# An attention kernel's side work in halves and in other slots

## The edit

Each half of a projection, of the out-projection and of the turned sums becomes a call with a slot of its own; only the values' projection and the out-projection get two different slots. The normalising, the turning of the context, the out-projection, the residual, the norm and some evictions move to later slots. The cast that makes the first part of the maxima goes from VectorE to ScalarE; VectorE keeps the subtraction. GpSimd's eight sign DMAs move from before its first step to behind it, with a semaphore of their own for `only_first`; and a small exp at the start makes ScalarE load its table early. Cut to its core:

```diff
     AT = {
-    "pe_turn_sums": 1, "dve_normalise": (1, 2), "pe_turn_ctx": 3, "act_take_ctx": 4, "pe_project_out": 7,
-    "dve_residual": 8, "dve_norm": 7, "pool_rstd": 13, "dve_norm_out": (13, 14, 15), "pe_hidden": (10, 10, 11, 12),
-    "act_relu": (9, 9, 11, 11), "pe_ffn_out": (13, 13, 14, 14), "dve_ffn_residual": (14, 15),
-    "dve_max_parts": (8, 0), "pe_turn_max": (10, 2), "act_take_max": (10, 2),
+    "pe_turn_sums": (1, 1), "dve_normalise": (2, 3), "pe_turn_ctx": 5, "act_take_ctx": 6, "pe_project_out": (8, 9),
+    "dve_residual": 10, "dve_norm": 10, "pool_rstd": 12, "dve_norm_out": (14, 15, 15), "pe_hidden": (10, 10, 11, 12),
+    "act_relu": (10, 10, 11, 12), "pe_ffn_out": (13, 13, 14, 14), "dve_ffn_residual": (14, 15),
+    "act_max_hi": (8, 0), "dve_max_lo": (9, 1), "pe_turn_max": (10, 2), "act_take_max": (10, 2),
...
-    "pe_q": 4, "dve_take_q": 4, "act_part_q": 6, "pool_lo_q": 6, "pe_k": 6, "act_take_k": 7, "pool_lo_k": 8,
-    "act_k_first": (12, 4), "pe_v": 12, "act_take_v": 0, "act_x_hi": 14, "pool_x_lo": 14,
+    "pe_q": (4, 4), "dve_take_q": 5, "act_part_q": 6, "pool_lo_q": 6, "pe_k": (6, 6), "act_take_k": 7, "pool_lo_k": 8,
+    "act_k_first": (13, 4), "pe_v": (12, 13), "act_take_v": 0, "act_x_hi": 14, "pool_x_lo": 14,
...
-            def project(stationary, moving, done):
-                for m in range(HALVES):
-                    for i, (k, left, right) in enumerate(passes):
-                        last = mm(ps_a[:, m * TOKENS:(m + 1) * TOKENS], stationary[:, left, k, m * P:(m + 1) * P],
-                                  moving[:, right, k, :], start=(i == 0), stop=(i == len(passes) - 1))
-                last.then_inc(done, 1)
+            def project(stationary, moving, done, m):
+                for i, (k, left, right) in enumerate(passes):
+                    last = mm(ps_a[:, m * TOKENS:(m + 1) * TOKENS], stationary[:, left, k, m * P:(m + 1) * P],
+                              moving[:, right, k, :], start=(i == 0), stop=(i == len(passes) - 1))
+                if m == HALVES - 1:
+                    last.then_inc(done, 1)
...
-            def turn_sums(d):
-
-                reached(pe, sums_out, d, 2, 2)
-                reached(pe, d_done, d, 1, 1, back=1)
-                for q in range(HALVES):
-                    for g in range(GROUPS):
-                        last = nc.tensor.transpose(ps_d[q][:, g * P:(g + 1) * P],
-                                                   sums[:, g, q * P:(q + 1) * P], ident[:])
+            def turn_sums(d, q):
+
+                if q == 0:
+                    reached(pe, sums_out, d, 2, 2)
+                    reached(pe, d_done, d, 1, 1, back=1)
+                for g in range(GROUPS):
+                    last = nc.tensor.transpose(ps_d[q][:, g * P:(g + 1) * P], sums[:, g, q * P:(q + 1) * P], ident[:])
                 last.then_inc(sums_turned, 1)
...
-            def max_parts(c, j):
-                reached(dve, max_set, c, 2 * HEADS, 2 * BLOCK_SLOTS * (j + 1))
-                reached(dve, m_turned, c, BLOCKS, j)
-                apart(dve, dve_passed)
-                nc.vector.tensor_copy(mx_parts[:, :, :, 0], mx[c.p][:, :, j]).then_inc(max_hi, 1)
+            def set_max_lo(c, j):
                 reached(dve, max_hi, c, BLOCKS, j + 1)
                 nc.vector.tensor_tensor(mx_parts[:, :, :, 1], mx[c.p][:, :, j], mx_parts[:, :, :, 0].bitcast(F32),
                                         ALU.subtract).then_inc(max_lo, 1)
...
             def normalise(d, q):
-                reached(dve, sums_turned, d, 1, 1)
+                reached(dve, sums_turned, d, HALVES, q + 1)
...
+            def set_max_hi(c, j):
+                reached(act, max_set, c, 2 * HEADS, 2 * BLOCK_SLOTS * (j + 1))
+                reached(act, m_turned, c, BLOCKS, j)
+                nc.scalar.copy(mx_parts[:, :, :, 0], mx[c.p][:, :, j]).then_inc(max_hi, 1)
...
             act.wait_ge(const_set, CONSTS)
+            nc.scalar.activation(mx[0][:, 0, 0, 0], zero_col[:, 0:1].broadcast_to([P, BLOCK_PAIRS]), ACT.Exp).then_inc(table_set, 1)
+            act.wait_ge(table_set, 1)
             act.wait_ge(first_in, 16 * FIRST)
...
-            nc.gpsimd.dma_start(only_first[:], t["only_first"]).then_inc(signs_in, 16)
+            nc.gpsimd.dma_start(only_first[:], t["only_first"]).then_inc(only_in, 16)
             nc.gpsimd.dma_start(res[0][0:2 * 4 * BLOCK_PAIRS, 0], t["max_sign"]).then_inc(sign_in, 16)
-            pool.wait_ge(sign_in, 16)
-            nc.gpsimd.tensor_copy(max_sign[:], res[0][0:2 * 4 * BLOCK_PAIRS, 0]).then_inc(sign_set, 1)
...
+            def set_signs():
+                pool.wait_ge(sign_in, 16)
+                nc.gpsimd.tensor_copy(max_sign[:], res[0][0:2 * 4 * BLOCK_PAIRS, 0]).then_inc(sign_set, 1)
...
-            run_steps(pool, step, {2: load_late, 3: split_late})
+            run_steps(pool, step, {1: set_signs, 2: load_late, 3: split_late})
```

More of the change, by code:

```diff
@@ L260, in build @@
             sem("first_in"), sem("ident_in"), sem("signs_in"), sem("wo_in"), sem("sign_in"), sem("sign_set"))
+        only_in, table_set = sem("only_in"), sem("table_set")
         late_in, ffn_in = sem("late_in"), sem("ffn_in")
@@ L281, in build @@
         guess, rstd_set, pool_passed = sem("guess"), sem("rstd_set"), sem("pool_passed")
-        CONSTS, SIGNS = 6, 1 + 4 * BLOCKS
+        CONSTS, SIGNS = 6, 4 * BLOCKS
         FIRST, LATE = 4, 4 * (STAGES - 1) + 2 + 2
@@ new lines, in project_q, with project_k @@
+            def project_q(a, m):
+                if m == 0:
+                    if a.u_min == 0:
+                        pe.wait_ge(w_lo_first, 1)
+                    reached(pe, x_lo, a, 2, 1)
+                    reached(pe, some_set, a, 1, 1)
+                    reached(pe, m_out, a, BLOCKS, BLOCKS, back=2)
+                project(w[a.stage]["q"], xq_parts, q_mm, m)
+            def project_k(a, m):
+                if m == 0:
+                    if a.u_min == 0:
+                        pe.wait_ge(w_lo_first, 2)
+                    reached(pe, x_lo, a, 2, 2)
+                    reached(pe, q_out, a, HALVES, HALVES)
+                project(w[a.stage]["k"], xkv_parts if a.stage else xq_parts, k_mm, m)
@@ L444, in scores, with project_v @@
+            def project_v(a, m):
+                if m == 0:
+                    if a.u_min == 0:
+                        pe.wait_ge(w_lo_first, 3)
+                    reached(pe, k_out, a, HALVES, HALVES)
+                    reached(pe, m_out, a, BLOCKS, 1, back=1)
+                project(xkv_parts if a.stage else xq_parts, w[a.stage]["v"], v_mm, m)
             def scores(b, slot):
@@ L533, in turn_ctx, with project_out @@
                 last.then_inc(ctx_turned, 1)
-            def project_out(d):
-                reached(pe, ctx_out, d, HALVES, HALVES)
+            def project_out(d, m):
+                if m == 0:
+                    reached(pe, ctx_out, d, HALVES, HALVES)
                 w_out = wo[d.stage]
                 if d.stage < 2:
[L539 to L542, removed]
-                else:
[L545 to L554, removed]
+                    for k in range(HALVES):
+                        last = mm(ps_d[1][:, m * TOKENS:(m + 1) * TOKENS], w_out[:, k, m * P:(m + 1) * P],
+                                  ctx_feat[:, k, :], start=(k == 0), stop=(k == HALVES - 1))
+                else:
+                    if m == 0:
+                        landed(pe, res_ready, d, 16)
+                    for k in range(HALVES):
+                        mm(ps_d[1][:, m * WIDTH:(m + 1) * WIDTH], ctx_feat[:, k, m * P:(m + 1) * P],
+                           w_out[:, k, :], start=(k == 0), stop=False, skip_group_check=True)
+                    for k in range(HALVES):
+                        last = mm(ps_d[1][:, m * WIDTH + k * P:m * WIDTH + (k + 1) * P],
+                                  res[d.p][:, k, m * P:(m + 1) * P], ident[:], start=False,
+                                  stop=(k == HALVES - 1), skip_group_check=True)
+                if m == HALVES - 1:
+                    last.then_inc(o_mm, 1)
             def hidden(d, m2):
@@ L583, in step @@
                 for k in range(HEADS):
-                    if d.valid and k == AT["pe_turn_sums"]:
-                        turn_sums(d)
+                    for q in range(HALVES):
+                        if d.valid and k == AT["pe_turn_sums"][q]:
+                            turn_sums(d, q)
                     if a.valid and k == AT["pe_count"]:
@@ L590, in step @@
                             turn_max(of, j, a)
[L591 to L596, removed]
+                    for m in range(HALVES):
+                        if a.valid and k == AT["pe_q"][m]:
+                            project_q(a, m)
+                    for m in range(HALVES):
+                        if a.valid and k == AT["pe_k"][m]:
+                            project_k(a, m)
+                    for m in range(HALVES):
+                        if a.valid and k == AT["pe_v"][m]:
```

(36 more changed lines are left out.)

## What the kernel has to compute

```python
def _mha(xq, xkv, Wq, bq, Wk, bk, Wv, bv, Wo, bo, mask, h):
    q, k, v = ...                      # (x @ W + b), split into heads
    scores = einsum(q, k) / sqrt(dk)
    scores = where(mask, scores, -1e9)
    return softmax(scores) @ v ... @ Wo + bo
# stage 0
x = tgt + _mha(tgt, tgt, ...)
# stage 1
x = x + _mha(x, encoder_out, ...)
x = x + (relu(x @ W1 + b1) @ W2 + b2)
# stage 2, no biases
out = einsum('bsd,de->bse', concat, W_O) + residual
return (out - mu) * rsqrt(var + LN_EPS) * gamma + beta
```

## The kernel as it stood

| | before |
|---|---|
| median time of 3 | 799.27 us (798.78 to 799.95) |
| profiled execution | 799.16 us, span 797.4 us |
| mean granted TensorE clock | 0.976 of full |
| TensorE busy (PE) | 710.8 us, 89% of the span |
| VectorE busy (DVE) | 417.8 us, 52% |
| ScalarE busy (ACT) | 433.9 us, 54% |
| GpSimd busy (POOL) | 261.2 us, 33% |
| chain that ended last | PE 77%, DVE 10%, issue 6%, ACT 3% |

### Profiler output for the unedited kernel

One profiled execution on the slowest core, in us unless ns is written; L12 is line 12 of the kernel. 1 busy time (PEld: TensorE's weight loads), 2 busy tenths in 40 slices (PEclk: granted clock), 3 DMA queues, 4 the chain that ended last, 5 costly groups with the idle time before them and its releaser, 6 DMA issues.

```text
span 797.4 us, 16564 instructions
## 1 busy us (share of the span) xinstructions
PE 710.8 (89%) x5248; PEld 567.4 (71%) x5328; DVE 417.8 (52%) x1371; ACT 433.9 (54%) x810; POOL 261.2 (33%) x289
## 2 busy tenths in 40 slices
PE   1779998989999999999999999999997988888883
PEld 1667776777777788887888878878876765676652
DVE  2276555566666553534444444435257476575632
ACT  1347666666666664545454555555555564555550
POOL 5435527332434233131313131323225245242111
PEclk9999999999999999999999999999999999999995
DMA  3545544537544452323233242414243353334001
GB/s 104 99 102 125 169 110 94 110 93 207 132 110 96 105 122 54 89 55 87 53 86 79 81 107 55 120 56 114 61 114 80 103 140 73 107 74 81 24 28 39
DMA packets 83428, 74.53 MB, mean 93 GB/s; under 512 B 16048, under 2 KB 82480, under 8 KB 83360
## 3 DMA queue, kind: packets, MB, share of 16 engines
q1 hardware_dynamic: 79968, 68.19, 35.5%
q10 hardware_dynamic: 2272, 2.95, 1.3%
q0 software_dynamic: 1120, 2.53, 1.0%
HBM read 28.69 MB, written 6.29 MB: 44 GB/s over the span
## 4 chain that ended last, share of the span: by engine, by line
PE 77%; DVE 10%; issue 6%; ACT 3%; DMA 2%; POOL 2%; SPq 1%; DVEq 0%; ACTq 0%; POOLq 0%
PE ps_a L417 14%; PE ps_s L455 12%; PE ps_o L512 11%; PE ps_t L497 10%; PE ps_d L577 7%; PE ps_d L566 7%; DVE ps_s L667 4%; PE ps_d L541 4%; PE ps_t L493 3%; PE ps_d L523 3%; PE ps_d L548 2%; PE ps_d L531 2%; DVE mx L667 2%; DMA k_second<-k_parts 1%; PE ps_d L551 1%
## 5 line engine op out<-in xcount | busy, mean ns | idle before, releaser
L857 ACT ACTIVATE probs<-ps_t 128x512 f32<-128x512 f32 x384 | 226.0, 599 | 224.2 <-PE ps_t L497 223.6
L667 DVE CUSTOM_DVE_ANT_0 ps_s<-ps_s,bias 128x256 f32<-128x256 f32 x384 | 153.3, 452 | 151.6 <-PE ps_s L455 150.5
L661 DVE TENSOR_REDUCE mx<-ps_s 128x2 f32<-128x512 f32 x192 | 132.2, 689 | 97.2 <-PE ps_s L455 95.4
L455 PE MATMUL ps_s<-k_second,q_stack 96*128 96x256 f32 x384 | 94.0, 328 | 24.1 <-DVE mx L667 23.7
L497 PE MATMUL ps_t<-q_stack,k_first 100*128 100x256 f32 x384 | 115.1, 382 | 0.5 <-ACT probs L857 0.5
L512 PE MATMUL ps_o<-probs,v_c 128*32 128x256 f32 x1536 | 106.2, 395 | 0.9 <-ACT probs L857 0.9
L455 PEld LDWEIGHTS ps_s<-k_second,q_stack 96*128 96x128 f32 x384 | 61.3, 194 | 44.5 <-DVE mx L667 42.8
L455 PE MATMUL ps_s<-k_first,q_stack 96*128 96x256 f32 x384 | 87.8, 312 | 4.5 <-ACT k_first L833 3.7
L946 POOL TENSOR_TENSOR q_parts<-qf,q_parts 128x512 fp32r<-128x512 f32 x24 | 30.7, 1279 | 166.3 <-ACT q_parts L826 166.2
L497 PEld LDWEIGHTS ps_t<-q_stack,k_first 100*128 100x128 f32 x384 | 77.0, 201 | 5.2
L979 POOL COPY bias_c<-bias_a 128x512 bf16<-128x512 bf16 x24 | 14.6, 609 | 198.2 <-issue 121.2
(11 more groups left out here) (99 smaller groups left out, 1059.2 us busy)
## 6 DMA issues: line engine op xcount, KB each, us to landing
q_stack<-q_parts SPq DMA_DIRECT2D x144, 128.0 KB, 3.2
k_second<-k_parts SPq DMA_DIRECT2D x144, 128.0 KB, 3.5
x_wait<-res SPq DMA_DIRECT2D x16, 256.0 KB, 2.6
xq<-x_wait SPq DMA_DIRECT2D x16, 256.0 KB, 3.2
xkv<-in_ctx SPq DMA_DIRECT2D x16, 256.0 KB, 3.8
res<-x_wait SPq DMA_DIRECT2D x16, 256.0 KB, 2.7
raw<-in_mask SPq DMA_DIRECT2D x16, 256.0 KB, 3.9
xq<-in_x SPq DMA_DIRECT2D x16, 128.0 KB, 2.7
```

The lines of the kernel that those rows point to most:

```text
L455: last = mm(ps_s[slot % 2][:, q * TOKENS:(q + 1) * TOKENS], q_stack[j][b.p][0:STACK_ROWS, pair_of(slot), q * P:(q + 1) * P], k_stack[0:STA ...
L661: nc.vector.tensor_reduce(mx[b.p][:, :, place[0], place[1], place[2]], ps_s[slot % 2][:].rearrange("p (t q) -> p t q", t=HALVES), AXIS.X, ...
L667: nc.vector.tensor_tensor_reduce(at, at, bias[b.p][:, q], 1.0, -HUGE, ALU.add, ALU.max, mx[b.p][:, q, place[0], place[1], place[2]:place[2 ...
L857: nc.scalar.activation(probs[:, slot // 4 % 2, slot % 4], ps_t[slot % 2][:], ACT.Exp, scale=SCALE).then_inc(exp_done, 1)
```

## Expected

TensorE was taken to bound the kernel, busy for 710.8 of 797.4 us. Start, last stage, first stage and middle stage summed as 799.3 - 4 - 8 - 3 + 7 = 791 us, range 782 to 799.

## Timing with the edit

Run time went down by 2.6%.

| | before | after |
|---|---|---|
| median time of 4 | 799.61 us | 779.50 us (778.28 to 780.65) |
| ratio | | 0.974, interval 0.971 to 0.977 |
| profiled execution, span | 797.4 us | 776.5 us |
| TensorE busy | 710.8 us | 691.4 us |
| VectorE / ScalarE busy | 417.8 / 433.9 us | 413.1 / 441.0 us |

To see where the 20.9 us of span went, the two traces are cut at ScalarE's cast `q_parts<-qf`, which runs once in each of the 24 units. A step is the time from one cast to the next. The table shows one execution of each kernel; the four timed executions of the changed kernel lie within 2.4 us of one another, so a difference of some tenths in one stretch is not firm.

A forecast was written before the change was run, and what follows sets the result against it.

The forecast's parts named there:

- the last stage: Units with the norm: moving the norm to slot 10 and the cast off VectorE cuts TensorE's waits for maxima, -8 us.
- The start: GpSimd's eight small DMA issues move behind the first unit's work, so bias and first projection begin about 4.5 us earlier: -4.
- The first stage: The same casts leaving VectorE in the first stage take off 3 us.
- The middle stage: In eight units the hidden layer waits for the later residual in slot 10, 1.1 us each uncovered: +7 to +9, say +7.
- The query's eviction: The query projection's later eviction about breaks even, because its readers come a slot later too.
- a risk: Full hidden-layer wait, about 0.5 us in each of 24 units for the query's eviction, last stage giving only 4 us: 803 us.

## Review

### Why the prediction was right on the sign and wrong on the size

The forecast was 791 us (range 782 to 799), a gain of some 8 us; the kernel took 779.5 us, a gain of 20. One term, the last stage, was 17 us too small; the stages that lost time lost more than forecast, which hid a part of that.

**The main cause of the measured gain.** The last stage, the eight units with the norm, took 179.0 us instead of 203.7 us, and two of the moves did it: the norm from slot 7 to slot 10, and the cast of the maxima from VectorE to ScalarE. Made alone on the kernel before, these two took the last stage to 181.8 us; the norm's move alone gave 9.0 us of it and the cast's alone 13.6 us.

In a step before, TensorE idled in two stretches, for 1.29 and 0.56 us in slot 10 and for 0.63 us and more in slot 2. The norm's move alone took away the first and let the one in slot 2 grow to 1.44 us; 7.3 of its 9.0 us are idle time of TensorE, and the clock still fell in every steady step. The cast's move alone left 1.81 us in slot 10 and 0.43 us in slot 2; 9.8 of its 13.6 us are busy time of TensorE, whose clock fell in one of the four steady steps instead of three. Both together left 0.43 us in slot 10 and 0.20 to 0.70 us in slot 2.

With the long waits went the fall of the clock: before, three of the four steady steps of this stage had 3.4 us at 1.2 GHz in them, after none had. One step went from 30.8 to 25.9 us. About 2.2 us of that are waits (4.0 to 1.8 us) and 2.5 us are TensorE's busy time (26.6 to 24.1 us for the same matmuls). Over the whole stage, TensorE's idle time fell by 12.9 us and its busy time by 11.8 us.

**The failed step: "I take off 8 us in all" for the last stage.** It measured 24.7 us. The mechanism, the norm and the cast leaving the way of the parts, was right; the term was three times too small. It was read from the waits alone, 10.4 us for the parts of the maxima and 10.9 us for the maxima. Even at face value they allow more than 8 us: 17.5 us of them went, and with the new waits counted the idle time fell by 12.9 us. The other part, TensorE at half clock after the waits, was put at nothing: it was in no row of waits at all, and four falls at 2.5 us each make some 10, an estimate, of the 11.8 us by which TensorE's busy time fell. It was to be seen in the granted clock of 0.96 and 0.94 in the stretches from 600 to 740 us, beside 1.00 in the middle stage, where TensorE hardly waits.

**The start, "-4": right,** 3.3 us. The first projection moved from 15.94 to 12.64 us, and no further because GpSimd then waits for the mask's DMA.

**The first stage, "3 us": near in size by luck,** 5.1 us in its nine later steps. The reason given was the cast leaving VectorE, and the cast's move alone made these steps 3.7 us slower: the subtraction it left behind went a slot later, behind the residual and the row maxima of slot 8, and began 2.8 us after the cast's end. In the changed kernel the residual stands in slot 10 and the out-projection's halves in slots 8 and 9, and the subtraction follows the cast within some 0.3 us. With the out-projection back in slot 7 and the residual back in slot 8 the stretch took 10.3 us more; which of the two counts for how much, and whether the halves themselves matter, was not tried. Another 1.8 us of the 5.1 lie in one step, in which the kernel before had a fall of the clock and the kernel after has none.

**The middle stage, "+7": too small as a sum, too large for its reason.** The stage took 11.7 us more, but 8.2 us of that are the query's eviction: with it alone put back early, the stage took 3.6 us more than before. The hidden layer does wait for the residual in its slot, 9.6 us in eight units, as forecast. But it is not a plain loss: with the query early it is still there whole, in those 3.6 us. With the out-projection and the residual early again that wait went and one for the parts of the maxima came, and the stage gained only 3.0 us.

**The query's eviction, "about breaks even": wrong.** The reason given, that its readers come a slot later too, does not hold: the key projection stays in slot 6 and waits for the eviction. With the eviction alone put back from slot 5 to slot 4 the changed kernel took 760.8 us, 17.7 us of span less. This one entry of the table cost nearly as much as the whole change gained. It was named as a risk, at 0.5 us in each of 24 units; it measured 0.7 us of span, behind a wait of 0.8 us.

**What stays open.** The moves of the normalising, the turned context, the values' projection and ScalarE's relu were not tried one by one. The single effects leave some 12 us of gain for them and for interactions: norm and cast -13.5, the out-projection with the residual -9.8, the query +17.7 and the start -3.3 make -8.9, and the change gave -20.9. What decides whether the clock falls is open too: the same two waits were followed by a fall in three steady steps of the kernel before and not in a fourth.

### What to carry to other kernels

Read a wait of TensorE together with the granted clock of its stretch: short waits in every step can cost as much again in matmuls at half clock, and no list of waits has that part. In a pipeline with fixed slots, keep on each engine's queue nothing that waits long in front of a result that another engine needs next, and follow each moved item to the slot of its reader. When one operation of a pair goes to another engine, look at what the one left behind now stands behind: here the hand-over itself took 0.03 us, and a slot later it took 2.7 us, because the residual and row maxima stood in front.

### What the runs showed of the hardware

- A tiny VectorE cast or subtraction (16 elements a partition) that starts while GpSimd runs a subtraction of 512 ends with it: 0.17 us alone, up to 1.26 us beside GpSimd. All 7 such cases of the kernel before and all 36 of the kernel after end 0.02 to 0.06 us after GpSimd's. On ScalarE the same cast took 0.19 to 0.22 us in all 48 cases. But the subtraction left on VectorE now met GpSimd instead: it took over 0.3 us in 27 of 48 cases, against 2 before.
- Waits of 1.29 and 0.56 us close together were followed by half clock in three of the four steady steps of the last stage before, and single ones of 1.43 to 1.85 us, most with one of 0.4 us behind, in all four with the norm alone moved. One of 1.81 us was in one of four with the cast alone moved, and one of 2.17 us was with the cast put back.
- At half clock 16 small matmuls took 1.92 us instead of 1.07 us. The step with a mean clock of 0.89, that is some 6.8 us at half clock, was 4.0 us longer than its neighbour.
